# Projecting the second graph convolution's table before its gather, and comparing one-hot columns from a PSUM bank

## The edit

1. **One-hots.** PE writes the column numbers once into a PSUM bank (`column_numbers`, a product of the identity with `IOTA`), bank 2 for the first convolution and bank 3 for the second, and `onehot` of these two reads them there instead of from `IOTA` in SBUF. For that the ring of `sum_bank` loses a bank in both loops; `turn` and `sums_turned` of the first convolution move from bank 2 to bank 7 and wait there for ACT's copy of the slice weights; the router's logits move from bank 3 to bank 2.
2. **The second convolution's projection** moves ahead of its gather. Between the convolutions, DVE writes normalised rows to `XS`, PE transposes them and multiplies them by `WG`, DVE scales the product by `DINV` into `ACC`, and the split into three parts follows, all in one software pipeline with the attention's output (`attended`, `projected`, `scaled`, `project_parts`). The attention's products keep 2 banks instead of 4. DVE then adds the bias times `deg * dinv` to all of `ACC`, which starts the sums, in 25 instructions.
3. **The second convolution's loop** loses the transposes and the projection: ACT scales a finished sum in place with a relu (`chunk_relu`), DVE adds it to `X`, and all later steps of a pair of tiles begin one group earlier.
4. SP issues the load of `WG` before the attention's slices are read back instead of behind it.

```diff
-            return PB[(0, 1, 2, 3, 5, 6, 7)[n // 2 % 7]] if st == "a1" else PB[n // 2 % 8]
+            return PB[(0, 1, 3, 5, 6, 7)[n // 2 % 6]] if st == "a1" else PB[(0, 1, 2, 4, 5, 6, 7)[n // 2 % 7]]
+        def columns(st):
+            return PB[2 if st == "a1" else 3][:, 0:P]
...
+            sp.wait_ge(sem("g1_mm"), NS)
+            sp.dma_start(wg[:, :, 0:D], a["L2_gnn_W"].rearrange("(b p) c -> p b c", p=P)).then_inc(sem("ld_wg"), 16)
             sp.wait_ge(sem("a1_mm"), BODY + SLOTS)
...
-            sp.wait_ge(sem("g1_mm"), NS)
-            sp.dma_start(wg[:, :, 0:D], a["L2_gnn_W"].rearrange("(b p) c -> p b c", p=P)).then_inc(sem("ld_wg"), 16)
             store_parts("g2")
...
+            def column_numbers(st):
+                pe.matmul(columns(st), IDENT[:, :], IOTA[:, :], start=True, stop=True).then_inc(sem("columns"), 1)
...
                             if n is not None:
-                                turn(st, n // CH, n % CH, 2, 1)
+                                if copied(g):
+                                    pe.wait_ge(sem(f"{st}_swt"), copied(g))
+                                turn(st, n // CH, n % CH, 7, 1)
...
-                for n in range(NT):
-                    if n > 3:
-                        pe.wait_ge(sem(f"{st}_out"), n - 3)
+                def attended(n):
+                    if n > 1:
+                        pe.wait_ge(sem(f"{st}_out"), n - 1)
                     for b in range(4):
-                        mm = pe.matmul(PB[4 + n % 4][:, 0:D], SWT[:, n * 512 + b * P:n * 512 + (b + 1) * P], MM[:, b * D:(b + 1) * D],
+                        mm = pe.matmul(PB[6 + n % 2][:, 0:D], SWT[:, n * 512 + b * P:n * 512 + (b + 1) * P], MM[:, b * D:(b + 1) * D],
                                        start=(b == 0), stop=(b == 3))
                     mm.then_inc(sem(f"{st}_y"), 1)
+                def projected(n):
+                    pe.wait_ge(sem("xt"), tiles_before("g2") + AHEAD + n + 1)
+                    pe.wait_ge(sem("rows"), rows_before("g2") + AHEAD + max(0, n + 1 - 4))
+                    for b in range(KB):
+                        mm = pe.matmul(PB[2 + n % 4][:, 0:D], XT[:, b * CW + n % CH * P:b * CW + (n % CH + 1) * P],
+                                       WG[:, b * GW:b * GW + D], start=(b == 0), stop=(b == KB - 1))
+                    mm.then_inc(sem("g2_mm"), 1)
+                pe.sem_inc(sem("g2_mm"), AHEAD)
+                pe.wait_ge(sem("ld_wg"), 32)
+                for i in range(NT + CH + 4):
+                    k = i - CH - 2
+                    if i < NT:
+                        attended(i)
+                    if 0 <= k < NT:
+                        turn("g2", k // CH, k % CH)
+                    if 0 <= k - 2:
+                        projected(k - 2)
...
-                    turn_now, project_now = at_stage(g, 0, BEGIN), at_stage(g, 1, BEGIN)
-                    fresh, last = at_stage(g, 2, BEGIN), at_stage(g, 6, BEGIN)
-                    two, three, four = (at_stage(g, o, BEGIN) for o in (3, 4, 5))
+                    fresh, last = at_stage(g, 1, BEGIN), at_stage(g, 5, BEGIN)
+                    two, three, four = (at_stage(g, o, BEGIN) for o in (2, 3, 4))
...
-                    if project_now is not None:
-                        if project_now:
-                            pe.wait_ge(sem("m2_combTc"), project_now)
-                        sums_projected("g2", project_now, 2, 4, 5)
...
-                    if turn_now is not None:
-                        if turn_now:
-                            pe.wait_ge(sem("m2_comb"), turn_now)
-                        sums_turned("a2", "g2", turn_now, 3, 4)
...
+            def project_parts(st):
+                for n in range(NT + 6):
                     if n < NT:
                         if n % CH == 0:
                             root(st, n // CH)
+                        act.wait_ge(sem(f"{st}_mm"), AHEAD + n + 1 - CH)
+                        to_xt(st, n // CH, n % CH)
+                    if 0 <= n - 4 < NT:
+                        act.wait_ge(sem("rows"), rows_before(st) + AHEAD + n - 3)
+                        act.activation(SPLIT[:, (n - 4) * W3:(n - 4) * W3 + D], tile(ACC, n - 4, D, ROW), ACT.Copy).then_inc(sem(f"{st}_hi"), 1)
+                    if 0 <= n - 6:
+                        act.wait_ge(sem(f"{st}_rest"), n - 5)
+                        act.activation(SPLIT[:, (n - 6) * W3 + D:(n - 6) * W3 + 2 * D], REST1[:, n % 2 * D:(n % 2 + 1) * D], ACT.Copy).then_inc(sem(f"{st}_mid"), 1)
...
+            def chunk_relu(st, j):
+                act.load(rows_at[0:len(STEPS[j])], CHK[0:1, STEPS[j][0]:STEPS[j][-1] + 1])
+                act.wait_ge(sem(f"{st}_acc"), BODY + min(DONE_AT[j] * GRP, SLOTS))
+                for t in range(len(STEPS[j])):
+                    c = act.snap(rows_at[t], min_val=0, max_val=NT - 1)
+                    acc = ACC[:, ds(c * ROW, D)]
+                    act.activation(acc, acc, ACT.Relu, scale=DINV[:, ds(c, 1)]).then_inc(sem(f"{st}_relu"), 1)
...
+                def scaled(t):
+                    v.wait_ge(sem(f"{st}_mm"), AHEAD + t + 1)
+                    v.tensor_scalar(tile(ACC, t, D, ROW), PB[2 + t % 4][:, 0:D], DINV[:, t:t + 1], None, ALU.mult).then_inc(sem("rows"), 1)
...
-                for i in range(NT + CH + 5):
+                for i in range(NT + CH + 9):
                     k = i - CH - 1
                     if i < NT:
                         added(i)
-                    if 0 <= k - 4:
-                        low(k - 4)
+                    if 0 <= k - 4 < NT:
+                        scaled(k - 4)
+                    if 0 <= k < NT:
+                        if k % CH == 0:
+                            own_scale(st, k // CH)
+                        ln_apply(st, k // CH, k % CH, False)
                     if i < NT:
                         stats(i)
-                    if 0 <= k - 2 < NT:
-                        rest(k - 2)
-                    if 0 <= k < NT:
-                        if k % CH == 0:
-                            scaled_rows(st, k // CH)
-                        row(k)
+                    if 0 <= k - 8:
+                        low(k - 8)
+                    if 0 <= k - 6 < NT:
+                        rest(k - 6)
...
-                                IOTA[:, :].unsqueeze(1).to_broadcast([P, GRP, P]),
+                                columns(st).unsqueeze(1).to_broadcast([P, GRP, P]),
                                 DREL[:, g * GRP:(g + 1) * GRP].unsqueeze(2).to_broadcast([P, GRP, P]), ALU.is_equal).then_inc(sem(f"{st}_oh"), 1)
...
+            line.step(v, v.tensor_tensor(T1[:, :], DEG[:, :], DINV[:, :], ALU.mult))
+            for t in range(NT):
+                line.mark(v.scalar_tensor_tensor(tile(ACC, t, D, ROW), CSTB[:, 5 * D:6 * D], T1[:, t:t + 1], tile(ACC, t, D, ROW), ALU.mult, ALU.add))
+            line.sync(v)
```

More of the change, by code:

```diff
@@ L709, in tokens, with copied @@
                     mm.then_inc(sem(f"{st}_tok"), 1)
+                def copied(g):
+                    return sum(tile_at(h, o, t) is not None for h in range(g + 1) for o, t in ((4, 0), (5, 1)))
                 begun = False
@@ L850, in biases @@
                     pe.matmul(PB[6 + u % 2][:, 0:m * D], COMBT[0:8 * m, :], B2D[0:8 * m, 0:m * D], start=True, stop=True).then_inc(sem("m2_y"), 1)
-                pe.wait_ge(sem("t1_out"), NT)
-                pe.wait_ge(sem("ld_wg"), 32)
+                pe.wait_ge(sem("rows"), rows_before("g2") + AHEAD + NT)
                 pe.wait_ge(sem("ld_m2"), 16 * (4 + PAIR))
@@ L1169, in _ @@
             act.activation(ATT, ATT, ACT.Exp, scale=0.125).then_inc(sem(f"{st}_exp2"), 1)
-            def parts_of(st):
-                for n in range(NT + 2):
+            def project_parts(st):
+                for n in range(NT + 6):
                     if n < NT:
@@ L1176, in parts_of @@
                             root(st, n // CH)
-                        act.wait_ge(sem("rows"), rows_before(st) + AHEAD + n + 1)
-                        act.activation(SPLIT[:, n * W3:n * W3 + D], tile(ACC, n, D, ROW), ACT.Copy).then_inc(sem(f"{st}_hi"), 1)
-                    if n > 1:
-                        act.wait_ge(sem(f"{st}_rest"), n - 1)
-                        act.activation(SPLIT[:, (n - 2) * W3 + D:(n - 2) * W3 + 2 * D], REST1[:, n % 2 * D:(n % 2 + 1) * D], ACT.Copy).then_inc(sem(f"{st}_mid"), 1)
-            parts_of("g2")
+                        act.wait_ge(sem(f"{st}_mm"), AHEAD + n + 1 - CH)
[6 more added lines that the diff above has]
+                        act.activation(SPLIT[:, (n - 6) * W3 + D:(n - 6) * W3 + 2 * D], REST1[:, n % 2 * D:(n % 2 + 1) * D], ACT.Copy).then_inc(sem(f"{st}_mid"), 1)
+            project_parts("g2")
+            def chunk_relu(st, j):
[5 more added lines that the diff above has]
+                    act.activation(acc, acc, ACT.Relu, scale=DINV[:, ds(c, 1)]).then_inc(sem(f"{st}_relu"), 1)
             def expert(j, e):
@@ L1629, in added @@
```

(21 more changed lines are left out.)

38 lines of the change are left out of this document (21 added, 17 removed).

## What the kernel has to compute

```
deg  = segment_sum(ones, dst) + 1                    # self loop
dinv = rsqrt(deg)
h    = layernorm(x) @ W
out  = segment_sum(h[src] * dinv[src] * dinv[dst], dst) + b   # with the self loop's row
x    = x + relu(out)
```

## The kernel as it stood

| | us |
|---|---|
| median of 3 runs | 2666.04 (2664.79 to 2672.12) |
| the profiled execution | 2665.69 |
| its span, first to last instruction | 2664.0 |
| first convolution's gather and sums, 361 to 935 | 574 |
| attention's small products, 935 to 1028 | 94 |
| attention's output and the split table, 1028 to 1095 | 67 |
| second convolution with the experts, 1095 to 1795 | 700 |

### Profiler output for the unedited kernel

The page is one execution under the profiler, slowest core; times in us unless marked ns, Lnnn a source line. Parts: engine busy times, 40 slices in busy tenths (PEclk is TensorE's granted clock), DMA queues, the critical chain, the costliest instruction groups (busy, mean ns, idle before and its releaser), DMA issues.

```text
span 2664.0 us, 35849 instructions
## 1 busy us (share of the span) xinstructions
PE 2162.6 (81%) x10864; PEld 1619.8 (61%) x10865; DVE 1656.6 (62%) x4554; ACT 558.6 (21%) x1127; POOL 1359.7 (51%) x1352
## 2 busy tenths in 40 slices
PE   3579956888877868259999989986999999973997
PEld 3457755555545526247777767775777777761776
DVE  5875436676756646557667676656777777775343
ACT  3523300111111111112222223232111111110331
POOL 7211047777777600477766666302777777752000
PEclk9789968999999977679999989997888888886999
DMA  6200133444434321655544444202333333321000
GB/s 193 63 25 12 41 97 102 118 110 117 113 108 112 99 100 34 206 153 149 142 130 123 134 131 121 69 9 84 102 104 107 104 107 106 106 78 36 10 20 19
DMA packets 118629, 252.73 MB, mean 95 GB/s; under 512 B 35507, under 2 KB 61485, under 8 KB 118494
## 3 DMA queue, kind: packets, MB, share of 16 engines
q0 software_dynamic: 70816, 206.43, 28.1%
q1 hardware_dynamic: 44462, 44.67, 5.3%
q10 hardware_dynamic: 3216, 0.01, 0.1%
HBM read 229.33 MB, written 21.43 MB: 94 GB/s over the span
## 4 chain that ended last, share of the span: by engine, by line
PE 40%; POOL 26%; DVE 14%; issue 12%; DMA 3%; ACT 3%; DVEq 2%; SPq 1%; ACTq 0%; POOLq 0%
POOL BIG L453 25%; PE PB L826 6%; PE PB L837 4%; PE PB L592 3%; PE PB L559 3%; PE PB L644 3%; PE PB L547 3%; DVE ACC L1684 3%; PE PB L586 2%; PE PB L641 2%; PE PB L666 2%; DMA BIG<-table,SRCI 2%; PE PB L703 1%; PE PB L667 1%; DVE X L1923 1%
## 5 line engine op out<-in xcount | busy, mean ns | idle before, releaser
L453 POOL DMA_INDIRECT BIG<-table,SRCI x832 | 840.8, 1011 | 498.4 <-issue 246.4
L453 POOL DMA_INDIRECT BIG<-parts,SRCI x416 | 417.3, 1003 | 360.8 <-DMA parts<-BIG 177.2
L1684 DVE TENSOR_TENSOR ACC<-ACC,PB 128x256 f32 x832 | 348.9, 419 | 369.9 <-PE PB L644 154.4
L963 PE MATMUL PB<-BIG,WA 128*128 128x264 f32 x832 | 329.5, 497 | 31.6 <-DVE BIG L2055 23.9
L641 PE MATMUL PB<-BIG,OH 128*128 128x256 f32 x832 | 248.1, 428 | 103.9 <-DMA BIG<-table,SRCI 57.2
L644 PE MATMUL PB<-BIG,OH 128*128 128x256 bf16 x1248 | 179.8, 286 | 82.0 <-DMA SW<-in_L_ffn_b 46.9
L641 PEld LDWEIGHTS PB<-BIG,OH 128*128 128x128 f32 x832 | 153.7, 206 | 133.3 <-DMA BIG<-table,SRCI 65.0
L826 PE MATMUL PB<-XT,WA 128*128 128x256 f32 (+1 forms) x832 | 212.1, 407 | 0.6 <-ACT HT L1189 0.6
L644 PEld LDWEIGHTS PB<-BIG,OH 128*128 128x128 bf16 x1248 | 124.2, 102 | 128.8 <-issue 49.4
L2085 DVE TENSOR_TENSOR ACC<-ACC,PB 128x264 f32 x416 | 176.5, 424 | 37.3 <-PE PB L963 25.6
L837 PE MATMUL PB<-WB,HT 128*128 128x256 f32 x800 | 188.4, 380 | 0.0
(11 more groups left out here) (452 smaller groups left out, 3300.0 us busy)
## 6 DMA issues: line engine op xcount, KB each, us to landing
BIG<-table,SRCI POOLq DMA_INDIRECT x832
BIG<-parts,SRCI POOLq DMA_INDIRECT x416
table<-ACC SPq DMA_DIRECT2D x10, 660.0 KB, 3.4
swtab<-HT SPq DMA_DIRECT2D x25, 256.0 KB, 2.4
BIG<-swtab SPq DMA_DIRECT2D x25, 256.0 KB, 4.0
parts<-BIG SPq DMA_DIRECT2D x5, 960.0 KB, 4.0
X<-in_x SPq DMA_DIRECT2D x1, 3072.0 KB
out<-X SPq DMA_DIRECT2D x4, 640.0 KB
```

What stands on the lines that cost most here:

```text
L453: g.indirect_dma_start(out=ring[:, k * width:(k + 1) * width], out_offset=None, in_=rows, in_offset=bass.IndirectOffsetOnAxis(ap=SRCI[:, n ...
L963: pe.matmul(PB[k % 4][:, 0:ROW], OH4[:, (q * GRP + k) * P:(q * GRP + k + 1) * P], G[:, (q * GRP + k) * ROW:(q * GRP + k + 1) * ROW], start ...
L1684: v.tensor_tensor(dst, dst, bank[:, k % 2 * D:(k % 2 + 1) * D], ALU.add).then_inc(sem(f"{st}_acc"), 1)
```

## Expected

POOL bounds the first convolution, DVE leads between, PE bounds the second. From 2665.7: −27 one-hots, +15 between, +1 bias, −46 projection, −9 earlier start and gathers, giving 2599.7, so 2600 us; range 2580 to 2636.

## On the chip

The edit saved 2.8% of the run time.

The changed kernel takes 2596.4 us (median of 4 runs) against 2668.4 before (median of 4): ratio 0.9717, interval 0.9701 to 0.9732. The profiled execution has a span of 2594.9 us, 69.1 less than before. The prediction was 2600, with a range of 2580 to 2636.

What follows compares the result with a forecast made beforehand.

Steps and rivals of the forecast that it cites:

- the term of 27 us: First convolution: one-hots with one operand in PSUM no longer delay POOL's gathers, saving 27 us, bounds 18 and 31.
- the softmax passes ... keep their part: First convolution: the 50 softmax passes with two SBUF inputs keep their share of the gathers' 37 us lateness.
- The row read (1.38 us for one gather): First convolution: a gather starting under a 0.69 us DVE instruction with two SBUF inputs takes 1.38 us.
- 2.87 forecast: Between the convolutions: PE becomes the bound at 2.87 us per tile, against about 2.4 on DVE.
- 2 more where the last tiles run at DVE's pace, and the hand-offs of the last tile, 3.3: End of the stage between the convolutions: 2 and 3.3 us beyond PE's 72, making 77 where 62.6 stood.
- Rival D: Between the convolutions: hand-offs set the pace, 4.3 us per tile, about +50 us, total 2635; chance 0.07.
- 0 to 6 us, taken as 1: Start of the second convolution: the bias instructions' two SBUF operands may hold up the first gathers, counted as +1 us.
- The cover named: Ahead of the second convolution: experts' loads hold PE's first pair until 1120.62, hiding the bias instructions' 11 us on DVE.
- The 4.0 us read for one pair: Second convolution: two tiles lose 4.0 us of transposes and projection on PE, 46 us for eleven pairs and the last tile.
- B: Second convolution: DVE takes over, PE waits for its adds, half the stage's gain goes, total 2627; chance 0.09.
- C: First convolution: one-hots go on delaying gathers, so the stage keeps its time, total 2627; chance 0.06.
- E: One-hots: a broadcast PSUM read slows while PE writes other banks, 2.4 us instead of 1.2, total 2725; chance 0.06.

Runs made afterwards that it cites:

- the experts later: The changed kernel with all experts' steps of the second convolution one group later again: ratio 0.9753 to the kernel before, median 2607.0 us.
- the work given back: The changed kernel with the second convolution's one-hots reading SBUF and PE doing the old transposes' and projections' work on constants, without waits: ratio 0.9898 to the kernel before.
- `low` first: The changed kernel with DVE subtracting the middle part at the start of a tile's step between the convolutions: ratio 0.973 to the kernel before.
- `scaled` on ACT: The kernel with `low` first, and ACT instead of DVE scaling the projected rows out of PSUM: ratio 0.9709 to the kernel before.

## Review

### Why the prediction came out, point by point

**What bounds each stage** was read rightly: POOL in the first convolution, PE in the second, and a new bound on PE between them while attention products last.

**One-hots.** The mechanism is right, and DVE pays nothing: 1218 ns in the mean against 1219. Mis-sized is the term of 27 us: POOL's busy time fell by 34.4 (430.7 to 396.3), past the upper bound of 31. The step that failed is "the softmax passes ... keep their part". They kept 2.8 of the 10 us that it left them (396.3 − 393.5). The split could have been read from the trace before, where 129 of the two convolutions' 130 gathers that are over 0.04 us late end 0.81 to 0.83 us behind the end of a DVE instruction: in the first convolution that is a one-hot for 45 gathers, 29.2 us late in all, and a softmax pass for 27, 8.0 us late. So the one-hots' own part was 29.2, and the rest of the 34.4 is the softmax's. How much the softmax keeps differs between traces: the four kernels that ran on another chip than the other experiments (the experts later, the work given back, `low` first, `scaled` on ACT) have a busy time of 400.5 to 402.0, up to 8.5 us of lateness, the changed kernel and the rest with the softmax in SBUF and the one-hots in PSUM 396.0 to 398.5. Whether the chip or the kernel makes the difference was not separated. The row read (1.38 us for one gather) was right; counting such delays into another execution was not.

**Between the convolutions.** PE's 2.81 us per tile stand against 2.87 forecast. Mis-sized is the end: "2 more where the last tiles run at DVE's pace, and the hand-offs of the last tile, 3.3" made 5.3, and it was 15.5 (85.8 from the first product to the last subtraction, less 25 × 2.81 = 70.3). The last five tiles wait for their common statistics, whose root ACT reaches late (the variance is ready at 1058.49, the root starts at 1061.58), PE idles and its clock falls, and what DVE and ACT still hold of the last tiles ends 6.1 us behind PE's last projecting product. The experiments took back 3.7 of the 8.4 us that the stage took beyond its forecast; the rest is read from the order of time and not shown. Rival D named these hand-offs, for the whole stage instead of its end.

**The bias pass.** "0 to 6 us, taken as 1" was 5.5, all of it on the path. The cover named, the experts' loads, hides the pass from the first pair, but not from the rows of the groups behind it. The first groups came out within 1 us of their forecast because the errors cancelled here too: 9.3 us for the earlier start and 2.9 for the one-hots, less 5.5 for this.

**Second convolution.** The 4.0 us read for one pair stand for all: the eleven pairs and the last tile show 46.9 us of such work and its waits in the trace before, and giving it back cost 3.8 a pair by the profiled executions, 3.4 by the ratios. The stage gained 52.5 behind its first groups instead of 46. Of the difference, 3.1 us are the stretch above, where PE's clock was higher in the changed kernel (94.8 to 91.8 over eleven pairs: 5.7 gained in the first six, which is most of why those periods saved 5.5 us each, and 2.7 lost again in the others), and some 3 us are shorter waits of PE. The sum left both out. Both are smaller than the spread of the stage between kernels with the same code.

**Rivals.** None came true as stated. Against B, PE's waits for DVE's adds in the second convolution fell from 9.9 to 7.3 us. Against C, no gather that starts under a one-hot is late. Against E, a broadcast read from PSUM costs the same with PE at work.

**A slip in the sum.** The bounds of its terms add up to about 2586 and 2639 us, not 2584 and 2640; nothing rests on it.

### What to carry to other kernels

Where POOL issues gathers back to back, look on DVE for instructions with two SBUF operands that run when a gather starts, and move either operand, even a small broadcast one, to PSUM; a run of such instructions holds a gather up to its end. A pipeline's stage is not costed by its steady pace alone: for the end, list what each in-order queue still holds ahead of the last batch's statistics. A forecast that hits by its sum is to be checked term by term, as errors of 6 to 8 us cancelled here. And one profiled execution is one draw: stages with the same code differed by up to 8 us among these traces.

### What was not expected of the hardware

A gather that meets a run of two-operand instructions is not let in between two of them: 6.46 us, to the end of the run of 10 us. In the trace before, nearly every late gather ends 0.81 to 0.83 us behind the end of a DVE instruction, however long it has waited. Equal work on PE took 5.9, 7.5 or about 9 us in the same place of the second convolution, at mean granted clocks of 1.00, 0.77 and about 0.62, the last two between the two levels of 1.2 and 2.4 GHz, and this in kernels with the same code in that stage. And delays of the same two softmax passes amounted to 2.5 us in the changed kernel run again and to 8.5 in the one with `low` first, which differ only in a later stage but ran on different chips.
